# Projection weights loaded as fp32 and converted on chip, value groups ordered by weight piece, ring copies moved ahead of the bias

### Which function is being tuned?

```
xn  = layernorm(x)
qkv = xn @ w_qkv                                  # 1024 x 3072
# windows of 4 tokens with stride 2, 8 heads of 128: softmax(q k^T / 32) v, then
y   = o @ w_out + b_out ;  s = y of all windows, added back at their tokens
h   = relu(xn @ W_fc^T)^2 ;  z = h @ W_proj^T     # 4096 hidden
f   = mean of the spikes of 5 steps:  reset = mem > 1; mem = 0.9 mem + z - reset
out = x + s * silu(f)
```

### Which lines change?

Only piece 0 of w_qkv is still cast in its transfer. Pieces 1 to 5 are loaded as fp32 by SyncE's queue into two staging areas used in turn, after the third x tile has been normalised and with x tiles 4 to 7 between them; VectorE converts rows 0 to 3 of the eight row blocks of each piece and ScalarE rows 4 to 7, into the same place in wq. The "v" groups of FIRST run through the four tiles with piece 4, then with piece 5. The transposes, statistics and copies of tiles 4 to 8 move within their engines' programs. w_out is loaded once all pieces are converted. In the steps, `ring_heads` comes ahead of the bias.

```diff
@@ -85,7 +85,7 @@
 def dense_order():
 
 
-    first = [("qk", 0, h) for h in range(16)] + [("v", i, nh) for i in range(4) for nh in range(2)]
+    first = [("qk", 0, h) for h in range(16)] + [("v", i, nh) for nh in range(2) for i in range(4)]
     before, after, fc = [], [], 0
     for i in range(NA):
         s, j = i // 4, i % 4
@@ -172,6 +172,9 @@
     sb("xs", [128, 8 * C], F32, 66560)
     sb("xt", [128, 3 * C], F32, 99328)
     sb("xnb", [128, 2 * C], BF16, 111616)
+
+    sb("stA", [128, 8 * 512], F32, 50176)
+    sb("stB", [128, 8 * 512], F32, 185344)
     sb("qr", [128, NH * RING], BF16, 115712)
     sb("kr", [128, NH * RING], BF16, 134144)
     sb("xnT", [128, 8 * RING], BF16, 152576)
...
@@ -259,7 +262,22 @@
     def x_landed(t):
         return (d_x0[t], 16) if t < 8 else (d_x[(t - 8) % 3], 16 * ((t - 8) // 3 + 1))
 
+    def staged(n):
+        return A["stA" if n % 2 == 1 else "stB"][:].rearrange("p (k c) -> p k c", k=8)
+
+    wq3 = A["wq"][:].rearrange("p (k c) -> p k c", k=8)
+
     def tensor_engine(E):
+        def weights_there(n, kc):
+
+            if n == 0:
+                if kc == 0:
+                    E.wait_ge(d_w[0], 16)
+            elif kc == 0:
+                E.wait_ge(v_cv, n)
+            elif kc == 4:
+                E.wait_ge(a_cv, n)
+
         def xn_ready(s):
             if s < 2:
                 E.wait_ge(v_xt, 4 * s + 4)
@@ -276,8 +294,8 @@
                 E.wait_ge(a_d if who == "act" else v_d, cnt)
             for kc in range(8):
                 if kind == "qk":
-                    if kc == 0 and w == 0 and part % 4 == 0:
-                        E.wait_ge(d_w[part // 4], 16)
+                    if w == 0 and part % 4 == 0:
+                        weights_there(part // 4, kc)
                     if kc == 0 and part == 0:
                         xn_ready(w)
                     base = 3 * C * kc + 128 * part
@@ -285,8 +303,8 @@
                     mm = E.matmul(bank[:], A["wq"][:, base: base + 128], xnT[:, kc, c0: c0 + 512],
                                   start=(kc == 0), stop=(kc == 7))
                 elif kind == "v":
-                    if kc == 0 and w == 0:
-                        E.wait_ge(d_w[4 + part], 16)
+                    if w == 0:
+                        weights_there(4 + part, kc)
                     if kc == 0 and part == 0:
                         xn_ready(super_of(w))
                         if w % 8 == 0 and 8 <= w < 32:
@@ -372,8 +390,8 @@
             keep_warm(8)
         for n, g in enumerate(FIRST):
             dense(g)
-            if n in (17, 19, 21, 23):
-                turn_xn_tile(4 + (n - 17) // 2)
+            if n in (13, 15, 19, 21):
+                turn_xn_tile({13: 4, 15: 5, 19: 6, 21: 7}[n])
         scores(0)
         for i in range(NA):
             for g in BEFORE[i][:2]:
@@ -478,6 +496,10 @@
                 take = E.activation(oT[:, :, 0: t1 - cut], src[:, :, lo + cut - t0: hi], AF.Copy)
             take.then_inc(a_ot, 1)
 
+        def convert(n):
+            E.wait_ge(d_w[n], 16)
+            E.activation(wq3[:, 4:8, 512 * n: 512 * (n + 1)], staged(n)[:, 4:8, :], AF.Copy).then_inc(a_cv, 1)
+
         E.wait_ge(d_c, 32)
         E.activation(A["mv"][:, 7:8], A["cf"][:, 18:19], AF.Ln, bias=A["cf"][:, 16:17]).then_inc(a_w, 1)
         rstd(0)
@@ -489,9 +511,10 @@
                 rstd(t + 2)
         for n, g in enumerate(FIRST):
             evacuate(g)
-            if n in (15, 17, 19, 21):
-                rstd(4 + (n - 15) // 2)
-        rstd(8)
+            if n in (2, 5, 9, 13, 18):
+                convert({2: 1, 5: 2, 9: 3, 13: 4, 18: 5}[n])
+            if n in (11, 12, 17, 18, 22):
+                rstd({11: 4, 12: 5, 17: 6, 18: 7, 22: 8}[n])
         for i in range(NA):
             if i in EARLY:
                 exps(i)
@@ -646,11 +669,25 @@
             statistics(t + 2)
         normalise(2)
         normalise(3)
-        for t in range(4, 8):
-            statistics(t)
-            normalise(t)
-            if t > 4:
-                take_xn(t - 1)
+        def convert(n):
+            E.wait_ge(d_w[n], 16)
+            E.tensor_copy(wq3[:, 0:4, 512 * n: 512 * (n + 1)], staged(n)[:, 0:4, :]).then_inc(v_cv, 1)
+
+        for n in range(1, 4):
+            convert(n)
+        statistics(4)
+        normalise(4)
+        statistics(5)
+        normalise(5)
+        take_xn(4)
+        convert(4)
+        take_xn(5)
+        statistics(6)
+        normalise(6)
+        statistics(7)
+        normalise(7)
+        convert(5)
+        take_xn(6)
         take_xn(7)
         statistics(8)
         normalise(8)
@@ -669,13 +706,13 @@
                 statistics(i + 10)
             if i + 9 < NT:
                 normalise(i + 9)
+            if i % 8 == 7 and i < 24:
+                ring_heads(i // 4 + 1)
             if i == 2:
                 E.wait_ge(d_bo, 16)
             if i + 1 not in EARLY:
                 for _k, t, nh in AFTER[i]:
                     add_bias(t, nh)
-            if i % 8 == 7 and i < 24:
-                ring_heads(i // 4 + 1)
         for kind, t, part in LAST:
             if kind == "fc":
                 square(part)
@@ -736,11 +773,24 @@
 
         for t in range(4):
             load_x(t)
-        for t in range(4, 8):
-            if t % 2 == 0:
-                E.wait_ge(d_w[2 + (t - 4) // 2], 16)
-            load_x(t)
-        E.wait_ge(d_w[5], 16)
+        src = wqkv_d.rearrange("(k p) c -> p k c", p=128)
+
+        def load_piece(n):
+            if n >= 3:
+                E.wait_ge(v_cv, n - 2)
+                E.wait_ge(a_cv, n - 2)
+            E.dma_start(staged(n), src[:, :, 512 * n: 512 * (n + 1)]).then_inc(d_w[n], 16)
+
+
+        E.wait_ge(v_xn, 3)
+        for n in range(1, 4):
+            load_piece(n)
+        load_x(4)
+        load_x(5)
+        load_piece(4)
+        load_x(6)
+        load_x(7)
+        load_piece(5)
         for t in range(8, 11):
             load_x(t)
         E.dma_start(A["bo"][:], bout_d).then_inc(d_bo, 16)
@@ -817,12 +867,10 @@
             E.wait_ge(d_o[n], 16 * len(range(n, NT, 3)))
 
     def gpsimd_engine(E):
-        wq3 = A["wq"][:].rearrange("p (k c) -> p k c", k=8)
-        src = wqkv_d.rearrange("(k p) c -> p k c", p=128)
         E.wait_ge(d_x0[0], 16)
-        for n in range(6):
-            E.dma_start(wq3[:, :, 512 * n: 512 * (n + 1)], src[:, :, 512 * n: 512 * (n + 1)]).then_inc(d_w[n], 16)
-        E.wait_ge(d_x[0], 16)
+        E.dma_start(wq3[:, :, 0:512], wqkv_d.rearrange("(k p) c -> p k c", p=128)[:, :, 0:512]).then_inc(d_w[0], 16)
+        E.wait_ge(v_cv, 5)
+        E.wait_ge(a_cv, 5)
         E.dma_start(A["wo"][:].rearrange("p (k c) -> p k c", k=8),
                     wout_d.rearrange("(k p) c -> p k c", p=128)).then_inc(d_wo, 16)
 
```

More of the change, by code:

```diff
@@ L239, in build_program @@
     p_d, p_s, p_t, p_o, p_y = (sem("p_" + n) for n in ("d", "s", "t", "o", "y"))
[L241 to L247, removed]
+    a_w, a_cv, a_d, a_e, a_ln, a_rs, a_pt, a_ot, a_g = (
+        sem("a_" + n) for n in ("w", "cv", "d", "e", "ln", "rs", "pt", "ot", "g"))
+    v_me, v_cv, v_d, v_va, v_xn, v_xt, v_sm, v_cd, v_pw, v_dup, v_h, v_ac, v_ot = (
+        sem("v_" + n) for n in ("me", "cv", "d", "va", "xn", "xt", "sm", "cd", "pw", "dup", "h", "ac", "ot"))
     PIECES = (range(18, 27), range(16, 18), range(0, 16), range(27, 32))
```

### Where does the old version spend its time?

One profiled execution on the slowest core, in us unless ns is written; L12 is line 12 of the kernel. 1 busy time (PEld: TensorE's weight loads), 2 busy tenths in 40 slices (PEclk: granted clock), 3 DMA queues, 4 the chain that ended last, 5 costly groups with the idle time before them and its releaser, 6 DMA issues.

```text
span 1419.6 us, 19556 instructions; the slowest of 8 cores (1415.8 to 1419.6 us)
## 1 busy us (share of the span) xinstructions
PE 1375.0 (97%) x6756; PEld 647.2 (46%) x6888; DVE 669.1 (47%) x1174; ACT 363.3 (26%) x633; POOL 43.1 (3%) x59
## 2 busy tenths in 40 slices
PE   7799999999999999999999999999999999999996
PEld 4344444444444454444444444444444444444443
DVE  2265565555553473363363264254265255246245
ACT  3243333333332243203103203202202302301300
POOL 1010010000010010000000000000000000000000
PEclk9899999999999999999999999999999999999999
DMA  9999989988666267041032032032023023012102
GB/s 172 191 190 173 152 145 155 131 171 142 147 120 140 53 208 237 1 127 52 1 104 74 1 105 75 1 104 75 1 79 100 1 67 106 7 37 76 36 21 84
DMA packets 100512, 137.06 MB, mean 97 GB/s; under 512 B 58176, under 2 KB 64448, under 8 KB 99392
## 3 DMA queue, kind: packets, MB, share of 16 engines
q1 hardware_dynamic: 79056, 89.65, 23.5%
q0 software_dynamic: 21360, 46.14, 19.1%
HBM read 113.89 MB, written 46.14 MB: 113 GB/s over the span
## 4 chain that ended last, share of the span: by engine, by line
PE 89%; DMA 6%; DVE 2%; issue 1%; POOL 0%; ACT 0%; DVEq 0%; SPq 0%; ACTq 0%; POOLq 0%
PE pD L305 31%; PE pS L417 15%; PE pO L417 15%; PE pD L285 11%; PE pD L296 7%; PE pD L314 7%; DMA wq<-w_qkv 3%; DMA pwT<-pw 2%; PE pO L360 1%; PE pS L335 1%; DMA xs<-x 0%; DVE pS L580 0%; DVE cc L582 0%; POOL wq L824 0%; PE pT L346 0%
## 5 line engine op out<-in xcount | busy, mean ns | idle before, releaser
L640 DVE TENSOR_TENSOR hsb<-hrl 128x512 bf16<-128x512 bf16 x256 | 108.1, 425 | 292.0 <-ACT hrl L440 291.9
L440 ACT ACTIVATE hrl<-pD 128x512 bf16<-128x512 f32 x256 | 153.0, 598 | 351.1 <-PE pD L305 344.3
L285 PE MATMUL pD<-xnT,wq 128*128 128x512 bf16 x993 | 224.2, 379 | 5.4 <-DMA wq<-w_qkv 3.2
L305 PE MATMUL pD<-xnc,fcA 128*128 128x512 bf16 x1006 | 222.7, 379 | 0.9
L305 PE MATMUL pD<-xnc,fcB 128*128 128x512 bf16 x1004 | 221.3, 379 | 1.1
L305 PEld LDWEIGHTS pD<-xnc,fcB 128*128 128x128 bf16 x1024 | 100.4, 98 | 120.7
L305 PEld LDWEIGHTS pD<-xnc,fcA 128*128 128x128 bf16 x1024 | 99.8, 98 | 119.8
L285 PEld LDWEIGHTS pD<-xnT,wq 128*128 128x128 bf16 x1024 | 97.6, 98 | 111.8 <-issue 4.4
L296 PE MATMUL pD<-wq,xnT 128*128 128x512 bf16 x512 | 121.2, 386 | 9.4 <-DMA wq<-w_qkv 6.1
L522 ACT ACTIVATE gsb<-acc 128x1024 bf16<-128x1024 bf16 x32 | 33.8, 1056 | 336.6 <-DVE acc L694 336.6
L314 PE MATMUL pD<-wo,oT 128*128 128x512 bf16 x506 | 114.6, 379 | 1.7 <-ACT oT L476 1.3
(11 more groups left out here) (64 smaller groups left out, 801.2 us busy)
## 6 DMA issues: line engine op xcount, KB each, us to landing
xi<-x SPq DMA_DIRECT2D x32, 512.0 KB, 5.2
out<-xi SPq DMA_DIRECT2D x32, 512.0 KB, 3.2
xt<-x SPq DMA_DIRECT2D x24, 512.0 KB, 7.2
xn_sc<-xnT POOLq DMA_DIRECT2D x8, 1024.0 KB, 8.0
st_sc<-stt SPq DMA_DIRECT2D x32, 256.0 KB, 3.8
wpr_sc<-w_projT POOLq DMA_DIRECT2D x16, 512.0 KB, 8.2
xnc<-xn_sc SPq DMA_DIRECT2D x8, 1024.0 KB, 9.0
sti<-st_sc SPq DMA_DIRECT2D x32, 256.0 KB, 5.4
```

Source lines behind the costliest of these rows:

```text
L285: mm = E.matmul(bank[:], A["wq"][:, base: base + 128], xnT[:, kc, c0: c0 + 512], start=(kc == 0), stop=(kc == 7))
L305: mm = E.matmul(bank[:], A["fcA" if part < 16 else "fcB"][:, w0: w0 + 128], A["xnc"][:, x0: x0 + 512], start=(kc == 0), stop=(kc == 7))
L440: E.activation(dst, pD[n % 3][:], AF.Relu if kind == "fc" else AF.Copy).then_inc(a_d, 1)
L640: E.tensor_tensor(A["hsb"][:, c0: c0 + 512], hr, hr, ALU.mult).then_inc(v_h, 1)
```

### What were the times without the change?

| what | value |
|---|---|
| median of 3 runs | 1420.4 us (1420.31 to 1420.56) |
| profiled execution, its own time | 1421.12 us |
| its span on the slowest core | 1419.6 us (cores: 1415.8 to 1419.6) |
| granted TensorE clock, all cores | 0.993 to 0.996 |
| PE busy | 1375.0 us (97%) |
| DVE busy / ACT busy | 669.1 us (47%) / 363.3 us (26%) |
| shares of the chain that ended last | PE 89%, DMA 6%, DVE 2% |
| of it, transfers into wq | 3% |

### What happened to the run time?

The edit hardly moved the run time (-0.27%).

The changed kernel takes 1416.8 us (median of five runs, 1413.1 to 1419.1), against 1420.5 before; all times here and below are of executions in which both dies held the same clock. The ratio is 0.9973, interval 0.9961 to 0.9985: 3.8 us faster, where about 10 were forecast.

What follows compares the result with a forecast made beforehand. TensorE was taken to bound the kernel. Gains of 3.5 us (first stage), 4.2 (ring copies) and 2 (ScalarE wait), about 10 us together, took 1420.5 to a forecast 1411 us, range 1404 to 1418.

Steps and rivals of the forecast that it cites:

- The sum is 3.5 + 4.2 + 2: Whole kernel: gains from the first stage, the ring copies and the ScalarE wait add up to about 10 us.
- That gains 3 to 4 us of the 76: First stage, before the scores: TensorE idles some 5 us for piece 5, groups end near 72 instead of 75.97.
- Piece 4, priced at 2.5 us: First stage: the fp32 weight piece 4 lands near 48 us and costs about 2.5 us.
- 4.4 us for ring copies behind the bias: Three ring copies in attention: TensorE's 4.4 us wait for them should mostly go, counted as 4.2.
- 2.3 us of ScalarE: TensorE's 2.3 us wait for ScalarE before a value group should mostly go, tiles 8 and 9 being treated earlier; counted as 2.
- The way to slower: First stage: fp32 pieces take 12 us each, piece 5 lands near 90, time about 1440 us; slower given 0.07.

### Why was the prediction wrong?

The forecast was 1411 us (1404 to 1418), 10 us faster; measured was 1416.8, 3.8 us faster. The sign held and the size did not. The main cause is a new wait on some cores, which no term of the sum had: in step 1 of attention GpSimd's transfers (a 1 MB store of transposed x, and two casting loads of W_fc) now run beside the DMA transposes that SyncE issues for tile 8, the ninth tile of 128 tokens. On three cores of the profiled execution the second of these transposes then landed 12 to 15 us after its issue, where it had taken about 3, and VectorE, ScalarE and TensorE waited for it in turn. With the store and the loads behind it held until tile 8's transposes had landed, and nothing else changed, the kernel took 1411.8 us: 5 of the missing 6 us.

- **"The sum is 3.5 + 4.2 + 2", one sum for all cores.** This is the step that failed. The time is that of the slowest core, and the sum put at nothing what else moves when TensorE's 2.3 us wait in the first step goes. GpSimd issues its store on TensorE's progress: it moved from 4.7 to 6.6 us behind the first transpose of tile 8 to 0.6 to 3.2 us behind it. On three cores of the profiled run that was too close: VectorE stood 6 to 10 us, and TensorE up to 4.8 us plus a group at low clock. Core 4 lost about 6.0 us that way and ended 2.5 us earlier than before, while core 1, with no such wait, ended 11.3 us earlier. On the five cores without that wait the gain was 7.1 to 11.9 us, near the 10 of the sum, but partly by luck: the first stage gave less than its term and the other two waits more, as the next points say.
- **"That gains 3 to 4 us of the 76" (the first stage).** Mis-sized at 3.5 us: the first scores start at 74.8 us on average, against 75.0. The mechanism was as told: VectorE's half of the last weight piece (piece 5) waits behind the layernorm factor of tile 7, which ScalarE makes only after its own half, and the plain loads ran at 301 to 324 GB/s, as forecast from 300 to 336. But pieces 1 and 5 landed 3 to 4 us later than reckoned (at 28.4 instead of 25 and at 61.9 instead of 58, on core 4), so TensorE waited 2.8 us for piece 1 as well, and after the 5.5 us idle not one group but two ran slow: 5.79 us instead of 3.6, at a granted clock of 0.50 to begin with. Piece 4, priced at 2.5 us, cost 0.3 to 1.3 us over the cores. With the factor of tile 7 made ahead of the conversion (and GpSimd's transfers held) the scores came 3.7 us earlier than with the transfers held alone, and the time fell from 1411.8 to 1409.5.
- **"4.4 us for ring copies behind the bias", counted as 4.2.** Right and a little low: the score starts give 4.9 us over three steps on every core, and with the copies put back behind the bias the kernel took 1422.0 us, no faster than before (ratio 1.0009, 0.9994 to 1.0024). So on the slowest core the whole gain is this small reordering; the rest of the change gains on the other cores and loses it again to the new wait on the late ones, as their spans show.
- **"2.3 us of ScalarE", counted as 2.** This wait of TensorE in front of a value group went, and on some cores a low clock behind it: 3.1 us on core 4, 4.8 on core 1. By the traces this gain is also what set off the collision, since it brings GpSimd's second store 2.5 to 4.2 us closer to its first, whose landing starts the transposes; no run puts that wait alone back.
- **The way to slower,** fp32 pieces at the casting queue's 170 GB/s, did not occur: the loads ran at 301 to 324 GB/s.

What is shown: what GpSimd issues in step 1 makes the transposes late, and holding all of it until tile 8's have landed ends the wait. Holding one part does less: with only the casting loads held the kernel took 1413.2 us, with only the store held 1415.9 and 1419.3 in two runs, and VectorE still stood for a transpose in both. What goes on inside the DMA engines is not shown. The Trainium skill ("DMA: Bandwidth & Descriptors", section "Issuing engines are not separate DMA queues") says that transfers started by any engine run on the same 16 DMA engines and interleave; the trace agrees, with a transpose that SyncE issues and that lands in 15.0 us beside GpSimd's transfers and in 4.1 us with these held, on the same core.

### What carries over to other kernels?

Before taking a wait out of the critical engine, list what other queues issue on that engine's progress, and check what each of those transfers will then run beside; a gap of a few us between two queues can be what keeps them apart. Where the metric is the slowest core, read a gain core by core: here four cores of the profiled execution ended 9 to 12 us earlier, and two others set the time. And where an engine has both a short instruction that others wait for and a long one that waits for a load, put the short one first if its input is there earlier.

### What did the runs show of the hardware?

DMA transposes are very sensitive to other traffic in this kernel. The second transpose of tile 8 landed in 2.9 to 3.3 us on all cores of the kernel before, in 11.7 to 15.0 us on the three cores of the changed kernel where the store was issued ahead of it, and in 2.9 to 5.4 us on the other five. A late transpose costs only where something waits for it: in the kernel before, tile 10's already landed in 15 to 20 us on every core, and VectorE waited for none. The DMA view of core 4 between 84 and 112 us gives count and median time to landing (tiles 8 to 10), first for the changed kernel, then with GpSimd's step-1 transfers held:

```profile
xnT<-xnb SPq DMA_TRANSPOSE x4, 12.3
```

```profile
xnT<-xnb SPq DMA_TRANSPOSE x4, 5.0
```

And a cast in the transfer cost the DMA engines about what a plain load of the same fp32 source costs. Between 21 and 42 us the kernel before (core 0) wrote 3.01 MB of bf16 on the casting queue and 0.66 MB on the other, that is 6.7 MB read in 21 us if each bf16 byte stands for two of fp32, or some 318 GB/s; the plain fp32 loads of the changed kernel (core 4) ran at 301 to 324 GB/s. Loading fp32 and converting on chip (1.23 us on VectorE and 1.91 us on ScalarE for 128x2048 each) therefore bought next to no transfer time.
